# A stack of four graph layers: second propagate stage with the normalization inside it, last two stages joined

## The chip, the cores and the metric

One NeuronCore of one Trainium2 chip runs the whole program. The metric is the device time of one execution in microseconds. Matrices are worked in tiles of 128 rows; 2048 rows are 16 tiles (`T` = 16), worked in pairs (`G` = 8). SP, ACT and POOL name the queues of SyncE, ScalarE and GpSimd; PE is TensorE and DVE is VectorE.

## The reference, cut to what matters

`x` is 2048 x 512, `adj` 2048 x 2048 and nearly empty. `ln` is a layer norm, `relu` a maximum with zero.

```python
h = relu(ln(x))
# layer 0: two steps, R = row-normalized (adj + I)
for s in range(2):
    A  = softmax of the largest logits of each row (kept until their sum is 0.9 of the row's)
    Xf = R @ Xf
    Xa = A @ Xa
    Z += Xf @ U1[s] + Xa @ U2[s]
x  = x + ln(h + Z) * gamma + beta            # x1
h  = relu(ln(x))
x  = x + adj @ (h @ weight) + bias           # x2; the product h @ weight is the support
h  = relu(ln(x))
x  = x + layer2(h)                           # x3; where the verdict of the fast path holds, layer2(h) is h
h  = relu(ln(x))
x  = x + elu(attention(h, adj) @ W_out + b_out)   # 16 heads over the 3 nearest entries of a row
```

Every matrix product is made of three half-precision products (high x high, high x low, low x high), so a 128 x 128 by 128 x 512 product of single precision is three matmuls. That is the helper `product`.

## The kernel before

The stages run one behind the other, each in a block of its own with semaphores, and `stage_done` puts a barrier of all engines behind it. Within a stage every engine has a hand-written order of instructions and waits on counting semaphores.

`stage_head` (lines 1235 to 1550) makes `h`, the first queries and keys, the products with `U1`, and loads and splits the later weights. It also stores `h` in DRAM (`m.nat[H1]`, L1306). `stage_first` does the first step of layer 0, `stage_second` (L1873) the second.

**Second propagate stage.** SP loads the turned `Xa` (`xt`, 4 MB in four parts, L1933), two panels of `R` and `xb`. The projections (`queries`, `weighed`) run from 629 us to 660 us. Then PE makes logits for tiles 0 to 3 between the first 8 of 16 `values` (`Xa @ U21`, 12 matmuls each, copied out by ACT and DVE as `xw`), then 16 `begin_y` (h + `Xa @ U20`, 14 matmuls each, `h` loaded from DRAM two tiles at a time), then logits 4 and 5. DVE does the first pair's selection while PE does `begin_y`.

Eight passes follow, each for a pair of tiles t, t+1. On PE: turn the selected exponentials (`turn_e`), `rows` (R times `xb`, 50 matmuls a tile, in quarters), `leave_rest`, logits for tiles two pairs ahead, and `attend` (48 matmuls a tile). The selection of the largest entries of a pair is a chain over three engines: ACT takes the exponential and counts entries above a guess (`probe`, four activations of 128 x 2048 for a pair, two probes a pair); POOL refines the guess by steps on 128 x 2 values (`guess`, `newton` twice, `leave_room`, the last of which raises `searched`); DVE cuts below the guess (`cut_below`, L1146), gathers and sorts the largest (`gather_top`, `sort_top`), settles ties (`settle`) and cuts the tile (`cut_e`, L1226). PE's `turn_e` waits for `cut_e`. ACT's order in pass p is: split pair p-1, `probe(p+1, 1)`, two exponentials, `probe(p+2, 0)`; for p = 1 it is `probe(2, 0)`, two exponentials, `probe(2, 1)`, `probe(3, 0)`, and only then the split of the next pair.

The sums `y` go to DRAM tile by tile (L1959).

**Finishing stage.** `stage_finish` (L2302) loads `y` and `x` again and for each tile does two normalizations and the support. The split of `h` into high and low (`o_split`) ends on POOL (L2424), and PE turns it and multiplies by the weight (`o_s`). On POOL a tile costs two powers, three or four 128 x 512 operations (L2414, L2420, L2424).

**Adjacency stage.** `stage_layer1` (L2452) multiplies the panels with the support (48 matmuls a tile), adds `x1`, makes `x2`, `x3` and the rows of the table for the last layer, and stores `x2` and `x3` in DRAM on ACT's queue. At its end a verdict is computed. POOL issues the first 6 of 48 gathers. `nc.values_load` reads the verdict, and the last stage `stage_near` (L2735) is under `nc.If`. That one issues 18 more gathers on POOL ahead of the first subtraction `z_turned` (L2789), which PE's output product `z_z` waits for.

## Time and profile before

| | |
|---|---|
| time, median of 3 runs | 1730.4 us (1729.33 to 1732.52) |
| time of the profiled execution | 1733.82 us |
| its span | 1732.0 us |
| PE busy | 1453.3 us (84%), 7547 instructions |
| DVE busy | 1159.6 us (67%) |
| ACT busy | 644.7 us (37%) |
| POOL busy | 576.3 us (33%) |
| mean granted clock of PE | 0.935 |
| DMA | 209.79 MB |

The span runs from the first to the last instruction of the profiled execution; its time is 1.8 us more. The median is 3.4 us under the profiled time. A PE that is busy 84% of the span need not be what sets the end in every stretch, so the stretches are read one by one.

### The profile page before, as it was taken

To read this page: it belongs to the slowest core of one execution; us is meant where nothing else is said; L and a number is where in the kernel's file an instruction comes from. 1 tells how busy PE (TensorE), PEld (TensorE's weight loads), DVE (VectorE), ACT (ScalarE), POOL (GpSimd) and SP (SyncE) were. 2 spreads that over 40 slices of the span, in tenths; PEclk is the share of its full clock that TensorE was granted. 3 is DMA by queue.
4 is the path that set the end of the run, shared out by engine and by line. 5 is a ranking of instruction groups with operands and counts; after the bars stand their busy time and mean duration, and the time that the engine had idled before them with its cause. 6 is when DMAs were issued, how large, how long until landed. Compare 5 with 4: busy or idle time off the path is not lost. (4 is left out here: it accounts for less than half of the span.)

```text
span 1732.0 us, 22552 instructions
## 1 busy us (share of the span) xinstructions
PE 1453.3 (84%) x7547; PEld 724.1 (42%) x7547; DVE 1159.6 (67%) x3041; ACT 644.7 (37%) x916; POOL 576.3 (33%) x1286
## 2 busy tenths in 40 slices
PE   5887769999999968887669999999545799996596
PEld 3543235444455433333324444444222344443364
DVE  4664688888889515555748988993166367667594
ACT  4643424434343215626265445511044222222132
POOL 2322413322233001604434543500077332221771
PEclk9999879999999989998879999999869999998798
DMA  4754444355433061140111111221331255451662
GB/s 167 266 184 145 158 170 163 120 174 176 146 135 110 25 250 55 61 146 25 37 37 63 47 43 68 74 73 49 113 118 61 83 180 185 174 201 65 199 221 75
DMA packets 67552, 209.79 MB, mean 121 GB/s; under 512 B 8418, under 2 KB 8418, under 8 KB 54372
## 3 DMA queue, kind: packets, MB, share of 16 engines
q1 hardware_dynamic: 53316, 176.28, 29.5%
q10 hardware_dynamic: 10272, 19.01, 2.9%
q0 software_dynamic: 3840, 12.98, 2.6%
q8 instruction: 61, 1.00, 0.2%
q14 instruction: 63, 0.52, 0.1%
HBM read 146.25 MB, written 62.00 MB: 120 GB/s over the span
## 5 line engine op out<-in xcount | busy, mean ns | idle before, releaser
L1133 DVE TENSOR_REDUCE p_table<-p_logits 128x1 f32<-128x2048 f32 x32 | 73.2, 2286 | 79.8 <-PE p_logits L2015 69.7
L1152 DVE MAX8 p_cand<-p_below 128x8 f32<-128x64 f32 (+1 forms) x832 | 121.6, 225 | 2.9
L986 POOL TENSOR_SCALAR p_table<-p_table 128x2 f32<-128x2 f32 x16 | 8.0, 502 | 313.6 <-ACT p_e L963 229.7
L171 PE MATMUL l_o<-sup,late_panel 128*128 128x512 f16 x256 | 97.0, 379 | 1.7 <-PEq L2323 1.7
L171 PE MATMUL p_out_a<-xa,p_et 128*128 128x512 f16 x256 | 97.0, 379 | 1.6 <-ACT p_a L1719 1.6
L171 PE MATMUL p_out_r<-p_xb,p_panel 128*128 128x512 f16 x256 | 97.8, 382 | 0.0
L172 PE MATMUL p_out_r<-p_xb,p_panel 128*128 128x512 f16 x256 | 97.8, 382 | 0.0
L173 PE MATMUL p_out_r<-p_xb,p_panel 128*128 128x512 f16 x256 | 97.6, 381 | 0.0
L171 PE MATMUL p_out_r<-xv,panel 128*128 128x512 f16 x256 | 97.4, 380 | 0.0
L172 PE MATMUL p_out_r<-xv,panel 128*128 128x512 f16 x256 | 97.3, 380 | 0.0
L173 PE MATMUL p_out_r<-xv,panel 128*128 128x512 f16 x256 | 97.1, 379 | 0.0
L173 PE MATMUL p_out_a<-p_xw,p_room 128*128 128x512 f16 x256 | 97.0, 379 | 0.0
L172 PE MATMUL p_out_a<-xa,p_et 128*128 128x512 f16 x256 | 97.0, 379 | 0.0
L173 PE MATMUL p_out_a<-xa,p_et 128*128 128x512 f16 x256 | 97.0, 379 | 0.0
L171 PE MATMUL p_out_a<-p_xw,p_room 128*128 128x512 f16 x256 | 97.0, 379 | 0.0
L172 PE MATMUL p_out_a<-p_xw,p_room 128*128 128x512 f16 x256 | 97.0, 379 | 0.0
L173 PE MATMUL l_o<-sup,late_panel 128*128 128x512 f16 x256 | 97.0, 379 | 0.0
L172 PE MATMUL l_o<-sup,late_panel 128*128 128x512 f16 x256 | 97.0, 379 | 0.0
L2144 ACT ACTIVATE p_unused<-p_room,p_table 128x2048 f16<-128x2048 f32 x32 | 64.2, 2007 | 56.3 <-POOL p_table L1024 55.8
L1048 POOL TENSOR_SCALAR p_table<-p_table 128x2 f32<-128x2 f32 x16 | 13.4, 839 | 188.5 <-ACT p_unused L2147 188.3
L963 ACT ACTIVATE p_e<-p_logits,p_table 128x2048 f32<-128x2048 f32 x16 | 31.5, 1967 | 118.6 <-DVE p_table L1138 118.6
L1170 DVE MAX8 p_top<-p_cand 128x8 f32<-128x256 f32 (+1 forms) x208 | 70.3, 379 | 6.5
(398 smaller groups left out, 3828.1 us busy)
## 6 DMA issues: line engine op xcount, KB each, us to landing
raw_panel<-in_adj_panels SPq DMA_DIRECT2D x16, 1024.0 KB, 6.5
first_row<-in_adj SPq DMA_DIRECT2D x16, 1024.0 KB, 6.8
panels<-panel SPq DMA_DIRECT2D x16, 1024.0 KB, 9.1
p_panel<-panels SPq DMA_DIRECT2D x16, 1024.0 KB, 4.9
late_panel<-panels SPq DMA_DIRECT2D x16, 1024.0 KB, 5.2
n_adj_row<-in_adj SPq DMA_DIRECT2D x8, 1024.0 KB, 5.8
y<-p_u SPq DMA_DIRECT2D x32, 256.0 KB, 2.0
near<-in_adj SPq DMA_DIRECT2D x8, 1024.0 KB, 8.1
```

The lines of the kernel that those rows point to most:

```text
L171: pe.matmul(out, ah, bh, start=start and i == 0, stop=False)
L172: pe.matmul(out, ah, bl, start=False, stop=False)
L173: last = pe.matmul(out, al, bh, start=False, stop=stop and i == n - 1)
L963: act.activation(self.e[:, t % (2 * self.E)], self.ps_l[:, :], ACT.Exp, bias=self.val["neg_max"][:, par, b:b + 1], scale=L, accum_out=self ...
L986: pool.tensor_scalar(v["goal"], v["total"], P_TOP, None, ALU.mult)
L1048: pool.tensor_scalar(v["count"], v["sign"], 0.5, N / 2, ALU.mult, ALU.add).then_inc(self.guessing, 1)
L1133: dve.tensor_reduce(self.val["row_max"][:, par, b:b + 1], self.ps_l[:, :], AX.X, ALU.max)
L1152: dve.max(self.cand[:, b, g], self.below[:, b, g * self.width:min(N, (g + 1) * self.width)])
L1170: dve.max(self.top[:, b, eight], self.cand[:, b].rearrange("p g k -> p (g k)"))
L2144: act.activation(unused[:, :], source, ACT.Relu, bias=bias, scale=1.0, accum_out=sel.val["over"][:, p % 3, b:b + 1]).then_inc(sel.probed, 1)
```

## The change

- **Memory and head.** `xa` (`h`), one `panel` tile and a 64 KB `room` are kept through the second stage; `room` holds by turns the adjacency rows, exponentials, `xt`, the support `sup` and `x1s`. The head doesn't store `h` any more (16 stores gone), the second stage doesn't load it.
- **Start of the second stage.** The first two of four parts of `xt` are loaded at the end of the first stage.
- **Order of the second stage.** `begin_y(t)` and `values(t)` alternate, with logits 0 to 5 between them; the selection of pair 0 on DVE, and both probes of pairs 0 and 1, lie beside them. ACT has both probes of pair p+1 in pass p, half by half, with the exponentials between.
- **Norm inside.** The layer norm of pair p-2 lies in pass p: DVE's add gives the row sum, ACT squares and scales, POOL shifts, takes the root, and does two 128 x 512 operations a tile. `x1` of tiles 0 to 9 goes to DRAM and comes back into `room`.
- **Support behind it.** The second normalization, turn and support product follow the last `attend` in the same block, in the tile order `order`, the first four tiles prepared before.
- **Last stages.** `stage_layer1` and `stage_near` are one block `stage_tail`. There is a `stage_done` ahead of it (there was none between `stage_finish` and `stage_layer1`); the `nc.If` around the last stage is gone, the verdict is read afterwards for the slow path alone. `x2` and `x3` are not stored. POOL issues three groups of 6 gathers, then does the subtractions of a group before the next group's gathers. At the end of the adjacency part the last turn comes behind `sequence` of the tile before.

```diff
@@ stage_first, SP
+                sp.wait_ge(row_summed, T)
+                for c in range(2):
+                    for b in range(2):
+                        sp.wait_ge(turned_stored[b], 32 * (c + 1))
+                    sp.dma_start(m.xt[:, 4 * c:4 * c + 4].rearrange("p t k n -> p t (k n)"),
+                                 m.turned[XA1, 4 * c:4 * c + 4].rearrange("t p n -> p t n")).then_inc(xt_loaded, 16)
@@ stage_second, PE
-                for t in range(4):
-                    logits_of(t)
-                    values(2 * t)
-                    values(2 * t + 1)
-                for t in range(8, T):
+                for t in range(T):
+                    if t < 4:
+                        logits_of(t)
+                    if t == 5:
+                        logits_of(4)
+                    if t == 8:
+                        logits_of(5)
+                    begin_y(t)
                     values(t)
-                for t in range(T):
-                    begin_y(t)
-                logits_of(4)
-                logits_of(5)
...
+                for i in range(T + 1):
+                    if i < T:
+                        turn_h2(i)
+                    if i:
+                        support(i - 1)
@@ stage_second, ACT, pass p
+                    if p > 1:
+                        square(l)
+                        square(l + 1)
+                    probe(p + 1, 0, 0)
+                    probe(p + 1, 0, 1)
+                    if p > 1:
+                        norm(l)
+                        norm(l + 1)
                     if q < T:
                         sel.exponential(act, q)
+                    probe(p + 1, 1, 0)
+                    probe(p + 1, 1, 1)
+                    if q < T:
                         sel.exponential(act, q + 1)
-                    if p == 1:
-                        probe(2, 1)
-                    if p:
-                        probe(p + 2, 0)
@@ stage_second, POOL, pass p
+                    if p > 1:
+                        center(two(l))
+                        shift_x(l)
+                        shift_x(l + 1)
+                        spread(two(l))
                     sel.newton(pool, p + 1, 0)
+                    if p > 1:
+                        dress(l)
+                        dress(l + 1)
                     sel.newton(pool, p + 1, 1)
                     sel.leave_room(pool, p + 1)
                     if p + 2 < G:
                         sel.guess(pool, p + 2)
@@ stage_second, DVE, ahead of the passes
+                sel.cut_below(dve, 0)
+                values(8)
+                sel.gather_top(dve, 0)
+                values(9)
+                sel.gather_top(dve, 1)
+                values(10)
...
+                sel.settle(dve, 0)
+                values(14)
+                sel.cut_e(dve, 0, 0)
+                sel.cut_e(dve, 0, 1)
+                values(15)
@@ stage_tail (was stage_layer1), PE
-                    turn(t - 2)
+                    if t <= T:
+                        turn(t - 2)
                     sequence(t - 3)
+                    if t == T + 1:
+                        turn(t - 2)
@@ stage_tail, POOL
-                gather(pool, m, 0)
+                for g in range(3):
+                    gather(pool, m, g)
+                for g in range(G):
+                    for b in range(2):
+                        pool.wait_ge(h_copied, 2 * g + b + 1)
+                        pool.tensor_tensor(turned4[:, g % 2, b, 1].rearrange("p c n -> p (c n)"), hidden[:, b],
+                                           turned4[:, g % 2, b, 0].rearrange("p c n -> p (c n)"), ALU.subtract).then_inc(h_low, 1)
+                    if g + 3 < G:
+                        wait(pool, h_ready, 2 * g)
+                        gather(pool, m, g + 3)
@@ gnn_stack
-                    held, m.sems = m.sems, []
-                    fast_holds = nc.values_load(m.verdict[0:1, 0:1].bitcast(I32))
-                    with nc.If(fast_holds > 0):
-                        stage_near(nc, m, a, out_view)
-                        m.stage_done()
+                    stage_tail(nc, m, a, out_view)
+                    m.stage_done()
```

The new functions of the second stage that these orders call, in short (`l` = 2p - 4, the pair whose norm is in pass p):

```python
def square(t):      # ACT, behind centered(t) from POOL
    act.activation(unused[:, 0:D], y[:, t % 4], ACT.Square, bias=ln_mean[:, t:t + 1], scale=1.0 / SX, accum_out=ln_square[:, t:t + 1])
def norm(t):        # ACT, behind scaled(t) from POOL
    act.activation(y[:, t % 4], y[:, t % 4], ACT.Identity, bias=ln_shift[:, t:t + 1], scale=ln_scale[:, t:t + 1])
def shift_x(t):     # POOL
    pool.tensor_tensor(x[:, t % 2], x[:, t % 2], beta, ALU.add)
def dress(t):       # POOL, behind normed(t)
    pool.tensor_tensor(y[:, t % 4], y[:, t % 4], gamma, ALU.mult)
    pool.tensor_tensor(x1_at(m, t) if t >= direct else y[:, t % 4], y[:, t % 4], x[:, t % 2], ALU.add)
def low_h2(i):      # POOL, split of h for the support
    pool.tensor_tensor(split[:, i % 4, 1], h2[:, i % 2], split[:, i % 4, 0], ALU.subtract)
```

## Rows read from the trace of the kernel before

**Rows 1.** Windows by stage: window, length, busy time of each engine, clock, DMA.

```profile
616.90:659.70 42.80, 25.10 (x105) 10.66 (x106) 13.08 (x24) 10.90 (x15) 0.10 (x1) 0.78 0.84 307
659.70:794.30 134.60, 108.26 (x464) 45.56 (x464) 68.33 (x190) 62.89 (x76) 41.46 (x172) 0.92 0.21 67
794.30:1237.60 443.30, 406.16 (x1968) 197.27 (x1968) 327.09 (x1122) 184.64 (x244) 150.25 (x517) 0.96 0.14 51
1237.60:1370.00 132.40, 62.42 (x320) 28.77 (x320) 69.26 (x193) 52.01 (x80) 80.32 (x80) 0.79 0.28 94
1370.00:1592.60 222.60, 217.68 (x1088) 101.90 (x1088) 151.79 (x305) 52.40 (x79) 61.32 (x64) 0.98 0.47 170
1592.60:1636.50 43.90, 14.09 (x101) 13.25 (x100) 24.39 (x60) 6.08 (x13) 26.15 (x28) 0.69 0.60 180
1636.50:1718.60 82.10, 82.10 (x496) 52.36 (x496) 59.05 (x87) 30.08 (x46) 46.80 (x39) 0.98 0.51 161
```

**Rows 2.** Timeline of TensorE (start, duration, engine, instruction, idle before), second stage.

```profile
629.39 0.61 PE L171 MATMUL p_logits<-p_room,w 128*128 128x512 f16 x1 [12.50 <-DMA p_room<-turned]
...
794.34 0.88 PE L2027 MATMUL p_logits<-ident,p_room 128*128 128x128 f32 x3 [5.46 <-ACT p_room L963]
...
881.31 0.61 PE L2035 MATMUL p_logits<-p_room,minus_ident 128*128 128x512 f16 x1 [28.24 <-ACT p_room L2128]
...
897.01 0.38 PE L171 MATMUL p_out_a<-p_xw,p_room 128*128 128x512 f16 x1
...
907.16 0.38 PE L173 MATMUL p_out_a<-p_xw,p_room 128*128 128x512 f16 x1
```

**Rows 3.** Windows, one for each pass of the second stage.

```profile
984.88:1038.82 53.94, 51.89 (x253) 24.93 (x253) 48.10 (x163) 28.64 (x37) 25.02 (x86) 1.00 0.17 59
...
1142.35:1189.87 47.52, 47.52 (x237) 23.51 (x236) 40.19 (x154) 8.21 (x16) 0.00 (x0) 1.00 0.19 67
```

**Rows 4.** Groups of VectorE's instructions in the pass from 931.24.

```profile
L1146 DVE SCALAR_TENSOR_TENSOR p_below<-p_room,p_table 128x2048 f32<-128x2048 f32 x2 | 4.6, 2350 | 0.1
...
L1133 DVE TENSOR_REDUCE p_table<-p_logits 128x1 f32<-128x2048 f32 x2 | 4.6, 2285 | 3.0 <-PE p_logits L2015 3.0
```

**Rows 5.** Groups of ScalarE's instructions in the same pass.

```profile
L2147 ACT ACTIVATE p_unused<-p_room,p_table 128x2048 f16<-128x2048 f32 x5 | 10.0, 2003 | 0.2
...
L2128 ACT CAST p_room<-p_logits 128x512 f16<-128x512 f32 x8 | 4.1, 594 | 1.6 <-PE p_logits L2027 1.6
```

**Rows 6.** Timeline of POOL, the search of one pair of tiles.

```profile
902.83 0.19 POOL L1048 TENSOR_SCALAR p_table<-p_table 128x2 f32<-128x2 f32 x1 [16.96 <-ACT p_unused L2147]
...
913.68 0.19 POOL L1127 TENSOR_TENSOR p_table<-p_table 128x2 f32<-128x2 f32 x1
...
936.85 2.29 POOL L1048 TENSOR_SCALAR p_table<-p_table 128x2 f32<-128x2 f32 x1 [3.35 <-ACT p_unused L2147]
```

**Rows 7.** Tiles of the finishing stage (count, duration in ns), and TensorE's timeline there.

```profile
L2420 POOL TENSOR_TENSOR x1s<-o_y,o_gamma x16: 1260/1262/1268, 1253.3 to 1349.8; 128x512 f32<-128x512 f32 x16
...
L2384 DVE TENSOR_TENSOR x1s<-x1s,o_x x16: 680/693/1625, 1254.5 to 1352.1; 128x512 f32<-128x512 f32 x16
...
L2424 POOL TENSOR_TENSOR o_split<-o_h,o_split x16: 1147/1152/1159, 1263.4 to 1361.4; 128x512 f16<-128x512 f32 x16
...
  PE o_bank L182: 68.4, 14
...
1276.09 0.61 PE L182 MATMUL o_bank<-ident,o_split 128*128 128x128 f16 x8
```

**Rows 8.** Timeline of TensorE and POOL, end of the adjacency stage and last stage.

```profile
1583.97 1.03 PE L182 MATMUL l_bank<-ident,l_split 128*128 128x128 f16 x8 [3.33 <-POOL l_split L2665]
...
1599.48 1.23 POOL L2731 DMA_INDIRECT near<-table,near_index  x1 [15.57 <-DMA table<-l_row]
...
1619.47 13.22 PE L2800 MATMUL z_h<-ident,near 128*128 128x128 f32 x96 [21.14 <-DVE near L2888]
...
1636.47 0.39 PE L2809 MATMUL z_z<-z_bias,z_level 33*128 33x512 f16 x1 [3.77 <-POOL z_turned L2789]
```

More of the change, by code:

```diff
@@ L1166, in sort_top, with sort_rounds @@
         dve.tensor_tensor(self.prefix[:, :, 0], self.m.check[:, 0, self.s, pair], v["goal"], ALU.subtract)
-        for r in range(self.M // 8):
+    def sort_rounds(self, dve, first, last):
+        for r in range(first, last):
             eight = slice(8 * r, 8 * r + 8)
@@ L1966, in _ @@
+                sp.wait_ge(a_ready, T)
+                for i in range(4, 8):
+                    load_x1(i)
+                sp.wait_ge(x1_stored, 16 * direct)
+                sp.wait_ge(late_panel, 32)
             @block.tensor
@@ new lines, in relu @@
+                def relu(i):
+                    if i < T:
+                        act.wait_ge(scale_made, i + 1)
+                        wait(act, h2_low, i - 1)
+                        if i == 0:
+                            act.wait_ge(sel.cut, T)
+                        act.activation(h2[:, i % 2], x1_at(m, order[i]), ACT.Relu, bias=shift[:, i:i + 1], scale=scale[:, i:i + 1]).then_inc(h2_made, 1)
+                        act.wait_ge(h2_made, i + 1)
+                        wait(act, turn_ready, i - 3)
+                        act.copy(split[:, i % 4, 0], h2[:, i % 2]).then_inc(h2_high, 1)
@@ L2172, in _ @@
-                probe(1, 0)
-                for t in range(T):
+                probe(0, 1, 0)
+                begin_y(5)
+                values(5)
+                probe(0, 1, 1)
+                sel.exponential(act, 4)
+                begin_y(6)
+                values(6)
+                probe(1, 0, 0)
+                begin_y(7)
+                values(7)
+                probe(1, 0, 1)
+                sel.exponential(act, 5)
+                for t in (8, 9):
+                    begin_y(t)
+                    values(t)
@@ L2193, in _, with step @@
+                for i in range(T + 1):
+                    if i < T:
+                        turn_copy(i)
+                        relu(i + 4)
+                    if i == 0:
+                        square(T - 1)
+                    if i == 1:
+                        norm(T - 1)
+                    if i:
+                        high_s(i - 1)
             @block.gpsimd
             def _(pool):
+                steps = Tally()
+                two = lambda t: slice(t, t + 2)
+                def step(operation):
+                    operation.then_inc(ln_step, 1)
+                    pool.wait_ge(ln_step, steps.next())
@@ L2464, in stage_layer1 @@
-def stage_layer1(nc, m, a):
+                values(4)
+                sel.peak(dve, 4)
+                for t in range(5, 8):
+                    values(t)
+                sel.peak(dve, 5)
+                sel.cut_below(dve, 0)
[3 more added lines that the diff above has]
+                sel.gather_top(dve, 1)
+                values(10)
+                sel.sort_begin(dve, 0)
+                sel.sort_rounds(dve, 0, 2)
+                values(11)
@@ new lines, in _ @@
+                add_a(T - 3)
+                for i in range(4):
+                    moments_of(i)
+                scales(0, 4)
+                add_r(T - 2)
+                moments_of(4)
+                moments_of(5)
+                scales(4, 2)
+                dve.drain()
+                add_a(T - 2)
+                for i in range(6, 10):
+                    moments_of(i)
+                scales(6, 4)
+                add_r(T - 1)
+                dve.drain()
+                add_a(T - 1)
@@ L2544, in _ @@
                 last.then_inc(spread, 1)
+                pe.wait_ge(bias_low, 1)
+                pe.wait_ge(m.tail_loaded, 16)
+                for g in range(G + 1):
+                    if g < G:
+                        turn_near(g)
+                    if g:
+                        output(g - 1)
             @block.vector
@@ new lines, in weigh_near @@
+                def weigh_near(g):
+                    dve.wait_ge(exp_made, g + 1)
+                    dve.tensor_reduce(total[:, :, :], weight[:, :, :, :].rearrange("p b k h -> p b h k"), AX.X, ALU.add)
+                    dve.drain()
+                    dve.reciprocal(inv[:, :, :], total[:, :, :])
+                    dve.drain()
+                    dve.tensor_tensor(weight[:, :, :, :], weight[:, :, :, :], inv[:, :, :].unsqueeze(2).broadcast_to(shape), ALU.mult)
+                    dve.drain()
+                    for b in range(2):
+                        rows = near[:, g % NEAR_BUFS, b, :, 0:D].rearrange("p k (h d) -> p k h d", d=DH3)
+                        for k in range(K):
+                            last = dve.tensor_tensor(rows[:, k], rows[:, k], weight[:, b, k].unsqueeze(2).broadcast_to([P, HEADS3, DH3]), ALU.mult)
+                        last.then_inc(weighted, 1)
```

974 lines of the change are left out of this document (474 added, 500 removed).

## The prediction

> **What bounds the kernel now.** I read the windows by stage first, then the idle time before TensorE's instructions, then the pass in which both search and product run. The reader is to see [rows 1] that PE is full in the adjacency stage (217.7 of 222.6 us) and at the end of the last stage, nearly full in the eight passes (406.2 of 443.3), and far from full in four places: the projections (25.1 of 42.8), the `values` stretch (108.3 of 134.6), the finishing stage (62.4 of 132.4) and the hand-over to the last stage (14.1 of 43.9). Those are what the change can empty. The single idle times [rows 2, 8] say what ends each: 12.50 us for the DMA of `xt`, 28.24 us in pass 2 for ACT's split behind a probe, 21.14 us for the gathers, 3.77 us for POOL's subtraction `z_turned`. In the finishing stage PE waited 68.4 us for POOL's `o_split` in 14 turns [rows 7]: POOL is its bound (80.3 us busy of 132.4 for 16 tiles, [rows 1]), started only behind the last pass.
>
> The sum is made against the profiled execution, 1733.8 us (span 1732.0); the median, 1730.4, is 3.4 us less, and I scale by their ratio at the end.
>
> **Part 1, start of the second stage: -8.5.** Two of four parts of `xt` are loaded behind the first stage, so the first projection no longer waits for the DMA. About 4 of the 12.50 us stay: the other engines' work starts that much later than PE's wait begins. Bounds: 0 (the load ends no sooner) to -12.5. Parts 3 and 4 have the time of the first projections to land.
>
> **Part 2, values and begin_y: 134.6 -> 106, -28.6.** The matmuls stay the same 464; at the pitch of `attend`, (907.16 - 897.01) / 47 = 0.216 us [rows 2], they are 100 us, and 108.3 were busy before. What ends last is the selection of pair 0, which pass 1 (`turn_e`) needs. Its chain: logits, peak and exponential of three tiles at 7.3 us each (2.3 of peak [rows 4], 2.0 of exponential, the rest DVE statistics and logits) let ACT begin `probe(0,0)` at 25; four activations with their accumulator reads are 4 x 2.15 = 8.6 [rows 5]; then an exponential and four copies (4.6), `probe(0,1)` and two copies (9.8), so 48.7; POOL from the end of the probe to `searched` 11.0 ([rows 6]: 902.83 to 913.87), 59.7; then DVE: two cuts 4.7 [rows 4], gathers 8.4, sort 15.5, settle 9.8, eight value lows 5.5 between them, the first `cut_e` 2.3: 46.2, so 105.9. I take 106; below it is PE's own 101.5, above it 120 (each DVE piece waits once for PE's `values` ahead of it, and POOL's steps lengthen when DVE runs, [rows 6]).
>
> **Part 3, eight passes: 443.3 -> 408, -35.3.** The 28.24 us idle time goes: `guess(2)` comes before the passes, and no probe of the pair after stands ahead of the split. Three kinds of passes stay. Passes 1 to 5 have logits, search and, from pass 2 on, the norm. PE's work is 47.5 [rows 3] plus 16 logits matmuls of 0.216: 51.0. DVE's is 54.0 less 3.0 of waiting for logits [rows 3, 4]: 51, its norm part small (the row sum falls out of the add). ACT gets squares and norms of two tiles, four 128x512 activations of 0.6 [rows 5], between split, probes and exponentials; the exponential of the first tile then ends at 29.4, where PE wants its logits bank at 28.1, which makes PE's pass 52.4. The new waits stand at bad places: ACT's squares wait for POOL's `centered` with both probes queued behind them, and POOL's `shift_x` waits for a load of `x` with `newton` behind it; each is free as long as its releaser, done in the pass before (the load) or a few us earlier (`centered`), is in time. I take 53 for each of five passes and 47.7 for the three without logits, as the last ones now: 265 + 143. The norm on POOL is new in these passes: six 128x512 operations of 1.26 [rows 7], 7.6 us, beside a search that has 11.0 at the second probe. The search's end, `searched(p+1)`, I put at 49 after the pass's start (probes end at 38, POOL 11), and DVE wants it at 51.5 or later, as its cut of the next pair is the last thing of its pass. Bounds for a pass: 51 (PE alone) to 59.
>
> What of it DVE and POOL cost each other is seen in two rows: POOL's tiny operation of 0.19 us took 2.29 while DVE's cut ran [rows 6], and DVE's add of 0.69 took 1.63 in the finishing stage while POOL had a 128x512 one [rows 7]. If each of the six new POOL operations delays DVE by its whole length, a pass is 7.6 longer, over seven passes 53 us; if they fall beside instructions with one operand, nothing. DVE's cuts with two operands in SBUF are 4 x 2.35 = 9.4 of some 52 us [rows 4], so I expect one or two collisions a pass, 1 to 2 us, inside DVE's slack against PE. The Trainium skill (SBUF — State Buffer, "Who interferes with whom") states this as an exclusive lock: a DVE instruction with two SBUF inputs and a GpSimd instruction that reads SBUF shut each other out for the whole instruction. By that rule and the worst order of the instructions the sum would be 53 us higher; the trace's 0.19 against 2.29 agrees with the lock itself.
>
> **Part 4, support: 132.4 -> 58.5, -73.9.** The first normalization and its loads of `y` and `x` are gone from behind the passes. A tile now costs PE a turn of 0.61 [rows 7] and 12 matmuls, 3.2 us; ACT five operations less the norm, about 2.5; POOL 1.15 (`o_split`'s successor, [rows 7]); DVE one add. So PE is the bound: 16 x 3.2 = 51.2, a start of 1.7 (four tiles are prepared beside the last `attend`), 2 of drain behind the last copy, and the last pair's norm, put at the end of `order`, hidden by the twelve tiles ahead of it: 57. The barrier ahead of the adjacency stage is new, 1.5. Bounds: 54 (all started early) to 85 (POOL with 2.4 operations a tile and a late start of 20).
>
> **Part 5, tail: -14.1.** PE's last turn (1583.97, waited 3.33 for the split [rows 8]) comes behind the sequence, and the table's last rows are written earlier by about 4, so the first gather behind them goes at 1595.5 and not 1599.48. The wait there is for the table's rows by DMA, which remains. Ahead of POOL's first subtraction stand 18 gathers of 1.25 [rows 8] where there were 24, so it is done at 1595.5 + 22.6 and some 2 for itself, 1620.4. On PE, output(0) stands behind the near products of two groups of 6.6 (13.2 for their 96 matmuls, [rows 8]), the first of which can begin at 1611, when the first group's six gathers have landed and DVE has weighed them: 1624.3, later than the subtraction and so the one that counts. It was 1636.47: -12.2; PE falls less long idle before it, which returns 2 of the 82.1 us of [rows 1] (granted 0.69 there before). Bounds: -8 (the three groups still hold back the subtraction) to -16.
>
> **Part 6, the rest: 0.** Sixteen stores of `h`, its loads, the stores of `x2` and `x3` and the branch go. They lie under a full PE (DMA share 0.47 in the adjacency stage, [rows 1]) or cost one read of a register: 0 to -3. The last stage is no longer behind a branch on a verdict; were DMA the cover that holds them, each would cost its own transfer of 1 to 2 us.
>
> **Sum.** -8.5 - 28.6 - 35.3 - 73.9 - 14.1 = -160.4: 1573.4 profiled, times 1730.4 / 1733.8 = **1570 us**.
>
> **Rivals.**
> *A. The search chain becomes the bound of the pass.* Both probes of a pair now lie in one pass, with squares and norms around them, and POOL has 7.6 us of new operations on its queue between guess and newton. For it: POOL's waits of 17.0 for ACT's probe [rows 6], and operations that stretch from 0.19 to 2.29; against it: PE idles only a few us in a pass now [rows 3]. If `searched` comes 6 us later than DVE's turn, it adds 6 x 7 = 42: about 1610. Chance 0.15.
> *B. The support stays bound by POOL or starts late.* POOL does split and, for the last tiles, the whole norm; at its present 80.3 / 16 = 5.0 a tile [rows 1] and a first split 13 behind the last pass, the stretch is 93 and not 58.5: about 1605. For it: [rows 7], 68.4 us of waits. Chance 0.11.
> *C. ScalarE switches tables.* The square may be in another set than the exponential; the trace's only table load took 1.28 us. Two a pass: 2 x 1.28 x 7 = 18, about 1588. Against it: one load served exponentials, copies and relu together. Chance 0.05.
> *D. Slower than before.* The change takes away 160 us. One mechanism undoes it: `newton(p+1)` on POOL stands behind `shift_x`, which waits for ACT's squares and for `x` from DRAM, and DVE's cut stands behind that. If this ring makes the chain long enough, DVE's selection begins only at 76 in place of 51 or so: it takes more than 23 us a pass, over seven passes, to be at 1730. The ring's own work sums to 38 + 11 + 7.6 = 57, so this needs a wait that no row shows. Chance 0.02.
> *The forecast* has 0.66 (own range 1556 to 1590), 0.01 is left for no change. A change of 0.2%, 3.5 us, is about what a measurement of this kernel can tell. Faster 0.97, same 0.01, slower 0.02. The range goes from 1556, the forecast with parts 2 and 3 at their low bounds, to 1612, so that A, B and C are in it.
>
> **What would show it right or wrong** in the profile after: idle time before the first projection near 4 us; first matmul of pass 1 about 106 us behind the last projection; no idle time over 10 us in a pass, passes of 53 and 47.7; 58 us from the last `attend` to the first adjacency matmul, PE busy 90% there; from the first gather to the first `z_z` 29 us. I am wrong if PE idles for `cut_e` in each pass (A), if it waits for `split` in the support (B), if ACT's row has table loads (C), or if the values stretch ends on a copy and not on DVE's selection.

## The result and the profile after

The changed kernel takes 1562.7 us (median, 1560.6 to 1563.1) against 1731.5 us of the kernel before on the same chip: a ratio of 0.902, 95% interval 0.8997 to 0.9041. The forecast was 1570 with a range of 1556 to 1612. The profiled execution has a span of 1560.4 us, 171.6 less than before; of this the forecast gave 160.4.

The windows by stage of the changed kernel (window, length, busy time of PE, its weight loads, DVE, ACT and POOL with instructions, clock, DMA share, GB/s), cut at the same events as [rows 1]: projections, values, the eight passes, support, adjacency, hand-over in three pieces.

```profile
615.66:649.71 34.05, 24.95 (x104) 10.60 (x105) 13.08 (x24) 10.90 (x15) 0.10 (x1) 0.87 0.80 293
649.71:754.93 105.22, 102.77 (x464) 45.76 (x464) 65.15 (x187) 62.16 (x76) 48.49 (x200) 0.98 0.12 43
754.93:1154.93 400.00, 398.20 (x1968) 195.39 (x1969) 345.78 (x1176) 213.71 (x297) 228.42 (x581) 1.00 0.23 80
1154.93:1209.23 54.30, 49.33 (x321) 25.87 (x320) 17.91 (x40) 34.14 (x59) 19.27 (x21) 1.00 0.06 20
1209.23:1427.44 218.21, 215.03 (x1088) 100.76 (x1088) 148.78 (x297) 51.01 (x79) 61.38 (x66) 1.00 0.36 134
1427.44:1436.70 9.26, 0.80 (x3) 0.21 (x3) 8.36 (x23) 2.35 (x4) 0.00 (x0) 0.61 0.23 88
1436.70:1452.10 15.40, 0.00 (x0) 0.03 (x1) 5.31 (x18) 0.28 (x1) 12.05 (x12) 0.50 0.66 184
1452.10:1466.80 14.70, 13.51 (x97) 13.18 (x97) 11.86 (x25) 3.69 (x8) 11.76 (x12) 0.84 0.62 165
1466.80:1560.40 93.60, 80.46 (x497) 52.05 (x496) 65.69 (x93) 32.13 (x48) 50.01 (x41) 0.96 0.42 129
```

Read against [rows 1], and with the hand-over of before cut at 1599.48, 1619.47 and 1636.47 [rows 8]:

| stretch | before | after | change | forecast |
|---|---|---|---|---|
| up to the end of the first stage | 616.9 | 615.7 | -1.2 | 0 |
| projections | 42.8 | 34.1 | -8.8 | -8.5 |
| values, begin_y | 134.6 | 105.2 | -29.4 | -28.6 |
| eight passes | 443.3 | 400.0 | -43.3 | -35.3 |
| finishing stage, now support | 132.4 | 54.3 | -78.1 | -73.9 |
| adjacency | 222.6 | 218.2 | -4.4 | |
| its end to the first gather | 6.9 | 9.3 | +2.4 | |
| first gather to first near product | 20.0 | 15.4 | -4.6 | |
| near product to `z_z` | 17.0 | 14.7 | -2.3 | |
| `z_z` to the end | 95.5 | 93.6 | -1.9 | |
| the last five together | 362.0 | 351.2 | -10.8 | -14.1 |

PE stands now at 91% of the span. The idle times of TensorE in the changed kernel (timeline: start, duration, instruction, idle before it and what ended it), those that answer to [rows 2, 8]:

```profile
619.55 0.59 PE L171 MATMUL p_logits<-room,w 128*128 128x512 f16 x1 [3.89 <-PEq L96]
...
649.71 0.58 PE L2088 MATMUL p_logits<-k_high,qw 128*128 128x512 f16 x1 [5.02 <-DVE qw L2467]
...
754.93 0.33 PE L2101 MATMUL p_logits<-ident,room 128*128 128x128 f32 x1 [2.45 <-DVE room L1228]
...
937.88 0.39 PE L2088 MATMUL p_logits<-k_high,qw 128*128 128x512 f16 x1 [0.45 <-ACT room L963]
...
1209.23 0.38 PE L171 MATMUL l_all<-room,panel 128*128 128x512 f16 x1 [2.59 <-PEq L96]
...
1452.10 0.55 PE L2714 MATMUL l_all<-ident,near 128*128 128x128 f32 x1 [15.57 <-DVE near L2843]
...
1466.80 0.39 PE L2723 MATMUL l_all<-panel 33*128 33x512 f16 x1
```

The 12.50 of [rows 2] is 3.89, the 5.46 ahead of pass 1 is 2.45, the 28.24 is gone. What is left in a pass is 0.45 us in front of the logits, waiting for ScalarE's exponential. The 21.14 of [rows 8] is 15.57, the 3.77 is none.

The passes one by one (windows of the changed kernel): the first, one with logits and norm, and the first without logits. They answer to [rows 3].

```profile
754.93:805.97 51.04, 51.04 (x253) 25.12 (x254) 48.16 (x163) 28.98 (x36) 15.92 (x62) 1.00 0.27 99
909.17:960.76 51.59, 51.14 (x253) 24.95 (x252) 48.71 (x166) 31.79 (x42) 35.70 (x96) 1.00 0.21 72
1012.37:1059.89 47.52, 47.52 (x238) 23.49 (x237) 44.89 (x155) 27.90 (x38) 33.03 (x84) 1.00 0.31 111
```

A pass with search and norm takes 51.59 us, PE busy 51.14 of it. The forecast had 53; the passes without logits came at 47.5, the forecast 47.7.

Where the search stands in that pass is seen in the timelines of POOL, VectorE and ScalarE (L2369 is `center`, L2252 a square, L1048 the end of the wait for a probe, L1127 raises `searched`, L1228 is `cut_e`, L1146 `cut_below`):

```profile
921.43 0.21 POOL L2369 TENSOR_SCALAR p_ln_mean<-p_ln_total 128x2 f32<-128x2 f32 x1
...
934.62 0.19 POOL L1048 TENSOR_SCALAR p_table<-p_table 128x2 f32<-128x2 f32 x1 [5.72 <-ACT p_unused L2245]
...
946.99 0.27 POOL L1048 TENSOR_SCALAR p_table<-p_table 128x2 f32<-128x2 f32 x1 [2.27 <-ACT p_unused L2245]
...
955.38 2.24 POOL L1113 TENSOR_SCALAR p_table<-p_table 128x2 f32<-128x2 f32 x1
...
957.71 2.69 POOL L1115 TENSOR_TENSOR p_table<-p_table,minus_one 128x2 f32<-128x2 f32 x1
...
961.94 0.20 POOL L1127 TENSOR_TENSOR p_table<-p_table 128x2 f32<-128x2 f32 x1
```

```profile
955.20 2.35 DVE L1228 SCALAR_TENSOR_TENSOR room<-p_below,check,room 128x2048 f32<-128x2048 f32 x1
...
957.48 2.35 DVE L1228 SCALAR_TENSOR_TENSOR room<-p_below,check,room 128x2048 f32<-128x2048 f32 x1
...
962.16 2.35 DVE L1146 SCALAR_TENSOR_TENSOR p_below<-room,p_table 128x2048 f32<-128x2048 f32 x1 [1.41 <-POOL p_table L1127]
```

```profile
924.05 0.76 ACT L2252 ACTIVATE p_unused<-p_u,p_ln_mean 128x512 f16<-128x512 f32 x1
```

`searched` comes at 961.94, 52.8 us behind the start of the pass at 909.17, where the forecast had 49. Two of POOL's tiny steps, 2.24 and 2.69 us, lie beside VectorE's two cuts of 2.35 us. Undisturbed, a step like the first takes 0.19 [rows 6]; the second takes 0.72 in the run with six POOL additions (below), where no cut lies beside it:

```profile
918.87 0.72 POOL L1115 TENSOR_TENSOR p_table<-p_table,minus_one 128x2 f32<-128x2 f32 x1
```

VectorE waits 1.41 us for `searched`. PE does not see it: the `cut_e` that it waits for next ended at 957.5, and PE turns that tile at 960.76.

### The profile page after: what moved, and what is told of

Its sections match the earlier page's. It is cut to its first block and busy times, and to the rows that moved or that the text cites. A ratio compares the mean times of both kernels' runs of the same rounds, so it can differ in the third digit from the quotient of the medians.

```text
span 1560.4 us, 22311 instructions
## 1 busy us (share of the span) xinstructions
PE 1422.4 (91%) x7547; PEld 717.7 (46%) x7547; DVE 1125.8 (72%) x2939; ACT 654.3 (42%) x948; POOL 601.4 (39%) x1320
## 5 line engine op out<-in xcount | busy, mean ns | idle before, releaser
L171 PE MATMUL p_out_a<-xa,room 128*128 128x512 f16 x512 | 194.4, 380 | 1.6 <-ACT p_a L1728 1.6
L173 PE MATMUL p_out_a<-xa,room 128*128 128x512 f16 x512 | 194.3, 380 | 0.0
L172 PE MATMUL p_out_a<-xa,room 128*128 128x512 f16 x512 | 194.3, 380 | 0.0
L963 ACT ACTIVATE room<-p_logits,p_table 128x2048 f32<-128x2048 f32 x32 | 62.7, 1960 | 139.3 <-DVE p_table L1138 139.3
L986 POOL TENSOR_SCALAR p_table<-p_table 128x2 f32<-128x2 f32 x16 | 12.1, 759 | 277.2 <-ACT room L963 276.6
L171 PE MATMUL l_all<-room,panel 128*128 128x512 f16 x256 | 97.2, 379 | 2.6 <-PEq L96 2.6
L173 PE MATMUL p_out_r<-p_xb,panel 128*128 128x512 f16 x256 | 97.2, 380 | 0.0
L172 PE MATMUL l_all<-room,panel 128*128 128x512 f16 x256 | 97.2, 380 | 0.0
L172 PE MATMUL p_out_r<-p_xb,panel 128*128 128x512 f16 x256 | 97.2, 380 | 0.0
L173 PE MATMUL l_all<-room,panel 128*128 128x512 f16 x256 | 97.2, 380 | 0.0
L171 PE MATMUL p_out_r<-p_xb,panel 128*128 128x512 f16 x256 | 97.1, 379 | 0.0
L2226 ACT CAST room<-p_logits 128x512 f16<-128x512 f32 x64 | 32.8, 600 | 115.5 <-PE p_logits L2101 115.5
L1146 DVE SCALAR_TENSOR_TENSOR p_below<-room,p_table 128x2048 f32<-128x2048 f32 x32 | 73.9, 2345 | 7.1 <-POOL p_table L1127 6.9
L171 PEld LDWEIGHTS p_out_a<-xa,room 128*128 128x128 f16 x512 | 50.0, 98 | 62.6 <-ACT p_a L1728 2.5
L173 PEld LDWEIGHTS p_out_a<-xa,room 128*128 128x128 f16 x512 | 50.0, 98 | 60.5
L172 PEld LDWEIGHTS p_out_a<-xa,room 128*128 128x128 f16 x512 | 50.0, 98 | 60.1
```

Source lines behind the costliest of these rows:

```text
L171: pe.matmul(out, ah, bh, start=start and i == 0, stop=False)
L172: pe.matmul(out, ah, bl, start=False, stop=False)
L173: last = pe.matmul(out, al, bh, start=False, stop=stop and i == n - 1)
L963: act.activation(self.e[:, t % (2 * self.E)], self.ps_l[:, :], ACT.Exp, bias=self.val["neg_max"][:, par, b:b + 1], scale=L, accum_out=self ...
L986: pool.tensor_scalar(v["goal"], v["total"], P_TOP, None, ALU.mult)
L1146: dve.scalar_tensor_tensor(out=self.below[:, b], in0=self.e[:, i], scalar=self.val["t"][:, par, b:b + 1], in1=self.e[:, i], op0=ALU.is_lt, ...
```

## The experiments

Differences of less than 3 us can't be read from the medians: the stretch ahead of the first `turn_e` in the first stage, which only the last of them changes, ends between 227 and 233 us from one profiled execution to the next. Such differences are read below from the lengths of stretches. Where an edit doesn't touch them, the passes and the support repeat within 0.1 us, values and the last stage within 0.6, the time from the first near product to `z_z` within 0.8, the projections within 1. The adjacency part took 219.9 instead of 218.2 us in three of the runs (PE busy 216.7 for the same 1088 matmuls, granted clock 0.99 for 1.00); this is left out of account.

**Undo the early load of `xt`.**

```diff
@@ stage_first, SP
-                for c in range(2): ... sp.dma_start(m.xt[:, 4 * c:4 * c + 4] ...
@@ stage_second, SP
-                load_xt(2)
-                load_xt(3)
+                for c in range(4):
+                    load_xt(c)
```

> All four parts of xt are loaded at the start of the second stage again, everything else as in the changed kernel (1562.7 us, span 1560.4). Theory (the load ended the wait before the first projection, and it is now hidden behind the first stage's last matmuls): the idle time before the first projection goes from 3.9 back to about 12.5 us and the time rises by 8 to 9, to about 1571. Rival (the wait would have been covered by other work anyway, the gain of this window has another cause): within 2 us of 1562.7.

Measured: 1571.4 us, +8.7. The idle time ahead of the first projection in this run:

```profile
628.63 0.61 PE L171 MATMUL p_logits<-room,w 128*128 128x512 f16 x1 [11.94 <-DMA room<-turned]
```

It is 11.9 for 3.9. So the load is worth 8 us, and the 3.9 that stay are spent at the block's start.

**A probe ahead of the split.**

```diff
@@ stage_second, ACT
+                    if p != 2:
                         probe(p + 1, 0, 0)
                         probe(p + 1, 0, 1)
...
+                    if p == 1:
+                        probe(3, 0, 0)
+                        probe(3, 0, 1)
```

> In pass 1 the first probe of pair 3 is put ahead of the split of pair 1 on ScalarE, as the kernel before had it; pass 2 leaves it out at its new place. Theory (the 28 us hole of the kernel before was this order: the probe waits for POOL's guess, and that for DVE's peaks and the whole search of pair 2): PE's idle time at its first split in pass 2 comes back with 20 to 30 us, the time is 1580 to 1592. Rival (the hole was made by something else, such as four probes of pair 1 and 2 lying late in the values stretch): under 9 us, the length of the probe itself, so below 1572.

Measured: 1578.9 us, +16.2; the passes 418.2 for 400.0. TensorE's timeline of pass 2:

```profile
824.79 0.61 PE L2109 MATMUL p_logits<-room,minus_ident 128*128 128x512 f16 x1 [15.78 <-ACT room L2226]
```

ScalarE in the same run, and in the kernel before (L1024 is the last step of POOL's guess):

```profile
815.73 2.00 ACT L2242 ACTIVATE p_unused<-room,p_table 128x2048 f16<-128x2048 f32 x1 [23.18 <-POOL p_table L1024]
```

```profile
872.32 2.00 ACT L2144 ACTIVATE p_unused<-p_room,p_table 128x2048 f16<-128x2048 f32 x1 [26.54 <-POOL p_table L1024]
```

The hole is back at its old place, behind the same wait: ScalarE stood 23.2 us (26.5 before) for POOL's guess of pair 3 and did 8.6 us of probes, and only then split. PE's part of it is 15.8 of 28.24 us, more than the 9 of the rival and less than the 20 I had expected. So the order is shown as the cause of the larger part; what made the other 12 us was not separated (pair 2's own search started later in the kernel before, too).

**A longer search.** Six or twelve 128x512 additions on POOL:

```diff
@@ stage_second, POOL, passes 2 to 7
                     sel.newton(pool, p + 1, 1)
+                    if p > 1:
+                        late_work(6)        # and 12
                     sel.leave_room(pool, p + 1)
```

> Six more 128x512 additions on POOL (7.6 us) directly ahead of leave_room in passes 2 to 7: each search ends 7.6 us later. Theory (a ring of two passes: searched, DVE's cut to its cut_e 47.4, turn_e, splits, probes, searched 53; it closes in 100.4 us where PE takes 103.2, so 2.8 are slack): (100.4 + 7.6) / 2 = 54.0 a pass, +2.4 in some six passes, +14 in all: 1577. Rival 1 (the search is paid in full in each pass): +7.6 x 6 = +45, 1608. Rival 2 (the search lies free): +0.

> Twelve such additions, 15.2 us. By the ring of two passes: (100.4 + 15.2) / 2 = 57.8 a pass, +6.2 in six passes, +37: 1600. Paid in full: +91, 1654. Free: +0.

Measured: 1588.1 (+25.5) and 1621.9 (+59.2); the eight passes 426.8 and 463.5 us for 400.0. Both forecasts by a ring of two passes were too low. From one `searched` to the next it is 56.4 us with six additions and 63.1 with twelve. What the additions took is in POOL's timeline (one row groups six, with six; twelve, with twelve), followed for the run with six by the shortest, median and longest of all 36 in ns, and by VectorE's second cut beside them:

```profile
906.06 10.48 POOL L2366 TENSOR_TENSOR w<-w 128x512 f32<-128x512 f32 x6
```

```profile
1099.20 17.18 POOL L2366 TENSOR_TENSOR w<-w 128x512 f32<-128x512 f32 x12
```

```profile
L2366 POOL TENSOR_TENSOR w<-w x36: 1037/1039/3060, 849.7 to 1116.3; 128x512 f32<-128x512 f32 x36
```

```profile
912.53 3.11 DVE L1228 SCALAR_TENSOR_TENSOR room<-p_below,check,room 128x2048 f32<-128x2048 f32 x1
```

Six take 10.5 us and twelve 17.2. Undisturbed, one takes 1.04 and the next begins 1.12 behind it, so six would be 6.7 and twelve 13.4 us; the expectations had 1.27 each, as POOL's additions of two different tiles take, while these read one tile twice. In each of the two rows two of the additions lie beside VectorE's two cuts and take 2.97 each, and the second cut takes 3.11 for 2.35. Take the additions away and 45.9 us stay in both (56.4 - 10.5, 63.1 - 17.2). The 63.1 is seen in two rows of `searched` of the run with twelve:

```profile
994.96 0.19 POOL L1127 TENSOR_TENSOR p_table<-p_table 128x2 f32<-128x2 f32 x1
...
1058.14 0.19 POOL L1127 TENSOR_TENSOR p_table<-p_table 128x2 f32<-128x2 f32 x1
```

So the ring closes within one pass, and the chain of waits of the run with twelve names it (engine and line, what it waited for, us in total, times, longest):

```profile
DVE p_below L1146 <- POOL p_table L1127: 47.0, 4, 12.6
...
PE p_logits L2088 <- ACT room L963: 31.0, 3, 11.9
ACT p_unused L2252 <- POOL p_ln_mean L2374: 29.4, 3, 11.4
POOL p_table L1048 <- ACT p_unused L2245: 21.7, 6, 5.0
```

ScalarE's square (L2252) waits for POOL's `ln_mean`, which stands behind `leave_room` and the guess; both probes stand behind the square, and so does the exponential for which PE waits ahead of its logits. That is a ring of POOL and ScalarE alone: center, square, probe, newton, probe, newton, leave_room, guess. In the changed kernel the cuts that there fell beside the additions fall beside two steps of the ring, which take 4.9 for 0.9 us (rows above), so its ring is 45.9 + 4.0 = 49.9 where PE takes 51.6: 1.7 us of slack a pass. Its trace shows a slack of this size: `center` is done at 921.6, and the square begins at 924.05, when the splits are done, 2.4 later.

**The norm's operations off POOL.**

```diff
@@ stage_second, POOL: shift_x, dress (tiles 0 to 9)
-                    ... x[:, t % 2], x[:, t % 2], beta ...
+                    ... x[:, t % 2, 0:2], x[:, t % 2, 0:2], beta[:, 0:2] ...
```

> POOL's 128x512 operations of the norm in passes 2 to 6 (the addition of beta to x, the product with gamma and the addition of x for tiles 0 to 9) are cut to two columns each, so this part of the norm is left out and the output changes; the waits stay. Six operations of 1.27 us a pass leave POOL. Theory (they lie in POOL's waits for ScalarE's probes and in the slack of the search's ring): 1561 to 1563, passes of 51.6 as before. Rival (they cost a part of each pass, by POOL's queue or by shutting out VectorE): passes of 50 to 51, 1555 to 1559.

The kernel leaves out nearly all of `beta`, `gamma` and the added `x` for these tiles, so its output is wrong. Measured: the eight passes 400.01 us for 400.00 (1559.1 us in all; its first stage's first turn came 4.6 us sooner). The six operations cost nothing where they lie. They would cost once the slack of some 2 us is used up, as the two runs before show.

**Four groups of gathers ahead.**

```diff
@@ stage_tail, POOL
-                for g in range(3):
+                for g in range(4):
                     gather(pool, m, g)
```

> POOL issues four groups of 6 gathers ahead of its first subtraction, as the kernel before had it, and not three. Theory: the first subtraction, done at 4.1 us before PE's first output product wants it, comes 7.5 later; PE waits about 3.4 there, and the time is 3 to 4 longer, 1566. Rival 1 (the order of the gathers was worth most of the 12 us that the hand-over to the last stage lost): +7.5 or more, 1570. Rival 2 (PE has other work): +0.

Measured: 1562.9 us. TensorE's timeline at the first output product:

```profile
1464.07 0.39 PE L2723 MATMUL l_all<-panel 33*128 33x512 f16 x1 [3.15 <-POOL panel L2941]
```

PE waits 3.15 us for the subtraction, where it waited 3.77 in [rows 8], but the stretch from the first near product to there is 16.2 for 14.7: +1.5. The near products of the second group, which wait 1.2 us in the changed kernel, came without a wait. The order of the gathers is worth about 1.5 us, 31.7 against 30.1 from the first gather to `z_z`. In the kernel before, with this same order, it was 37.0 [rows 8]; the other 5.3 come from what else was removed there, see the run with the late bias.

**The last turn first.**

```diff
@@ stage_tail, PE
-                    if t <= T:
-                        turn(t - 2)
+                    turn(t - 2)
                     sequence(t - 3)
-                    if t == T + 1:
-                        turn(t - 2)
```

> The last turn of the adjacency part comes ahead of the sequence of the tile before, as in the kernel before. Theory: PE waits there 3 us for POOL's split instead of working 2.6 us of products, so the last sequence ends about 1.2 to 2.6 later and the first gather with it: 1564 to 1565. The prediction had put 4 us on it. Rival: VectorE's five last tiles, not PE, set the end of the table, and the time stays within 0.5 of 1562.7.

Measured: 1562.8 us. The adjacency part is 222.1 for 218.2, with PE's old wait in it:

```profile
1423.65 0.34 PE L182 MATMUL l_all<-ident,l_split 128*128 128x128 f16 x3 [3.27 <-POOL l_split L2920]
```

From its end to the first gather it is 6.6 for 9.3. Together +1.2: both theory and rival hold in part. PE ends 3.9 sooner by the change: 2.2 are idle time, and 1.7 are matmuls behind the wait of 3.27, which ran at a granted clock of 0.51 for 3.1 us. But VectorE still has the scores of five tiles to make, and gives 2.6 of it back.

**Three times the split on POOL.**

```diff
@@ stage_second, POOL, low_h2
+                    for _ in range(2):
+                        step(pool.tensor_tensor(split[:, i % 4, 1], h2[:, i % 2], split[:, i % 4, 0], ALU.subtract))
```

> POOL does the split of each tile of the support three times (3.45 us a tile for 1.15; PE takes 3.03). Theory (PE bounds the support stretch, POOL has 1.9 us to spare a tile): POOL becomes the bound, 16 x 3.45 + its start gives 3.45 - 3.03 = 0.4 a tile, +7, and its first two splits are up to 5 later: 1567 to 1575. Rival (the stretch is bound by the chain of engines for a tile, not by the busiest one): +2.3 on each tile, +37, 1600.

Measured: 1578.0 us; the support stretch 69.3 for 54.3, +15.0. TensorE's timeline shows one of its waits for POOL:

```profile
1182.63 0.34 PE L182 MATMUL p_logits<-ident,p_below 128*128 128x128 f16 x3 [2.66 <-POOL p_below L2399]
```

It lies between the two: 37 us more on POOL cost 15. Of these 9.7 are idle time of PE, and 5.3 are the same matmuls taking longer (PE busy 54.7 for 49.3, granted clock 0.93 for 1.00). With one split, no such wait is there; the support is bound by PE (49.3 of 54.3 busy), and POOL has under 2 us a tile to spare.

**A second barrier.** `m.stage_done()` twice behind the second stage.

> A second barrier of all engines between the support and the adjacency part, empty of work. Theory: PE's wait of 2.59 us there grows by the price of one barrier, about 1 to 1.5 us (the estimate of the prediction), 1564; rival: a barrier costs all of the 2.6 us that PE stood there, 1565.3.

Measured: 1559.3 us, the wait ahead of the first adjacency product:

```profile
1203.68 0.38 PE L171 MATMUL l_all<-room,panel 128*128 128x512 f16 x1 [2.92 <-PEq L96]
```

It is 2.92 for 2.59: an empty barrier costs 0.33 us. The other 2.3 I put down to the copy and the subtraction behind the last product, which were not taken out. Both numbers that I had expected were too high.

**Pair 0's search later.** `late_work(8)` ahead of `leave_room(pool, 0)`: eight of the additions, 9.0 us in the trace and not the 10.2 that I had expected.

> Eight more 128x512 additions on POOL (10.2 us) ahead of the leave_room of pair 0, in the values stretch. Theory (the selection of pair 0 ends this stretch, as PE waited 2.46 us for its cut): pass 1 begins later by 10 us, or by more if VectorE's later selections are pushed too, 1572 to 1574. Rival (PE's own matmuls set the stretch, the chain has slack of several us): +5 or less.

Measured: 1568.0 us; the values stretch 112.7 for 105.2 (+7.5), the passes 402.0 (+2.0, all of it PE's busy time, 400.2 for 398.2), so +9.5 for 9.0; the median shows only 5.3 of it, since what lies ahead of the values was 3.8 us shorter in its profiled execution. PE waits for the cut:

```profile
758.91 0.48 PE L2101 MATMUL p_logits<-ident,room 128*128 128x128 f32 x1 [5.51 <-DVE room L1228]
```

The selection of pair 0 ends this stretch, as the prediction's chain had it; PE's own work ends only 2.45 us sooner.

**The bias late.**

```diff
@@ stage_tail, ACT (and VectorE's subtraction behind scores(0))
-                act.activation(b_out[0:1, :], raw_bias[0:1, :], ACT.Copy, scale=32.0).then_inc(bias_high, 1)
...
                 exp_scores(0)
+                act.activation(b_out[0:1, :], raw_bias[0:1, :], ACT.Copy, scale=32.0).then_inc(bias_high, 1)
```

> The three copies of b_out on ScalarE and the subtraction on VectorE stand behind the first exponential and the first scores again, as in the kernel before, where the block of the last stage began behind the branch. Theory (the 4.6 us by which the first near product now comes sooner behind the first gather are the branch's late start of the block, 2.1, and this bias chain, 2.5): from the first gather to the first near product 15.4 becomes 17.9 us, and the time is 1 to 2.5 longer, 1564 to 1565. Rival: the bias chain is hidden there too, +0, and the branch alone was the 4.6.

Measured: from the first gather to the first near product 18.0 for 15.4, +2.6, and 1.4 less in the next stretch; 1559.4 us in all. The same waits stood in the kernel before (timeline of VectorE):

```profile
1611.07 0.45 DVE L2903 TENSOR_SCALAR z_mask<-near_value 128x48 f32<-128x48 f32 x1 [11.19 <-PEq L2498]
...
1611.86 0.26 DVE L2863 TENSOR_TENSOR z_score<-near,score 128x96 f32<-128x96 f32 x1
...
1615.62 0.68 DVE L2909 TENSOR_TENSOR z_bias<-z_hidden,z_bias 1x512 f16<-1x512 f32 x1 [2.17 <-ACT z_bias L2850]
```

There the sixth gather of the first group had been issued by 1607; VectorE was held by the end of the block, the read of the verdict and the branch until 1611.07 and made the mask and the scores then, and it waited 2.17 us for the bias ahead of the weights. In the changed kernel it is ready when the rows land:

```profile
1446.97 0.31 DVE L2818 TENSOR_TENSOR l_score<-near,score 128x96 f32<-128x96 f32 x1 [8.91 <-DMA near<-table,near_index]
...
1448.97 0.26 DVE L2834 TENSOR_REDUCE l_total<-l_weight 128x32 f32<-128x96 f32 x1 [0.35 <-ACT l_weight L2980]
```

Of the 4.6 us the bias chain explains 2.6. The other 2.0 are in the trace of the kernel before: the last rows of its first group landed at 1609.8, the scores began at 1611.86, where the changed kernel begins them as the rows land. Between the two lie the end of the block (until 1610.3), the read of the verdict (0.5 us), the branch, and the mask.

The same stop held POOL, and with it the subtraction that `z_z` waited for. POOL's queue in the kernel before (L2498 is the end of the block; each gather is followed 1.25 us later by the next elsewhere):

```profile
1606.02 0.95 POOL L2731 DMA_INDIRECT near<-table,near_index  x1 [0.30 <-issue]
1610.96 0.52 POOL L2779 MEMSET z_bias<- 128x512 f16 x1 [3.99 <-POOLq L2498]
...
1611.82 0.95 POOL L2731 DMA_INDIRECT near<-table,near_index  x1 [0.15 <-issue]
```

The seventh gather comes 5.8 us behind the sixth, so 4.5 us were lost in the queue that decided `z_z` there. This is most of the 5.3 us by which the run with four groups is faster than the kernel before. The branch was not put back by itself.

**A version to beat both.**

```diff
@@ stage_first, PE, p == 1
+                        rows(t, 0)
+                        rows(t, 1)
                     turn_e(t - 2)
@@ stage_tail, VectorE
+                rank(1)
                 for t in range(T):
+                    if t == T - 1:
+                        weigh(t - 4)
+                        score(t - 4)
                     add_support(t)
...
-                    if t % 2 == 0:
-                        rank(t + 1)
+                    if t % 2 and t + 2 < T:
+                        rank(t + 2)
...
-                for t in range(T - 5, T):
+                for t in range(T - 4, T):
```

> A version to beat both: in the first stage both halves of rows(2) are put into PE's idle time of 27 us ahead of the first turn_e; in the tail VectorE's eight ranks (4.6 us each) go one tile earlier, the first into its wait for the first product, so that the scores of tile 11 come ahead of the last tile and only four are left at the end. Expected: -5.3 for the second half of rows(2), which stood behind the second turn (the first half covered a wait that stays), and -2.8 for one tile less of weigh and score behind the last sequence: 1554.6. Rival: the first stage's passes are set by the selection on VectorE, which nothing makes earlier, and only the -2.8 shows: 1560.

Measured: 1558.8 us, ratio 0.9013 (0.9000 to 0.9025) against the kernel before. The windows of the adjacency part and of the time from its end to the first gather:

```profile
1209.28:1426.61 217.33, 215.03 (x1088) 100.90 (x1088) 150.44 (x301) 51.14 (x79) 61.41 (x66) 1.00 0.36 134
1426.61:1433.95 7.34, 0.80 (x3) 0.21 (x3) 6.59 (x19) 2.35 (x4) 0.00 (x0) 0.70 0.29 111
```

They are 217.3 + 7.3 for 218.2 + 9.3: -2.8, as worked out; of it -0.9 in the adjacency part and -1.9 behind it. The moved rows gave 0.1: PE's idle time of 27 us became 12.2, 1.8, 7.3 and 1.5, and the passes behind came no sooner, as VectorE's selection sets them. By the stretches that it changes this version is 2.9 us faster than the changed kernel; by the ratios alone (0.9013 and 0.9019, with overlapping intervals) that is not shown.

## Why the prediction was right

**Where it holds.** The time lies 0.5% under the forecast. The first two of five terms hit within 0.8 us, the next two were 8.0 and 4.2 too small, the fifth 3.3 too large. Part 1: 8.5 forecast, 8.8 by the windows, 8.0 by its undoing. Part 2: the stretch was to end 106 us behind the projections on VectorE's cut, and it does at 105.2; holding back that search by 9.0 gave 9.5. The passes without logits came at 47.5 of 47.7. The slower-than-before rival and the tables' one never showed.

**Part 2, partly by luck.** The chain was the right one, but its pieces were not all right: 25 + 8.6 + 4.6 + 9.8 is 48.0 and not the 48.7 of the text. The second probe ended at 49.7, `searched` came at 60.9 instead of 59.7, and VectorE's part from there to the end of the first `cut_e` took 44.3 instead of 46.2.

**Part 3, the size of a pass.** The step that missed is the exponential's wait: ScalarE was to hold PE by 1.3 us and I rounded the pass up to 53. The wait is 0.45, the pass 51.6; over five passes that is 7.6 of the 8.0 us missed here. The search was later than I put it (52.8 for 49), because POOL's steps met VectorE's cuts, and it cost nothing, because PE wants the cut 3 us later than VectorE makes it. Rival A's mechanism is real and near, but its place is not VectorE's turn: it is ScalarE's square behind `center`, some 2 us from deciding. That is the ring of rival D. Its work was summed there to 57 us, more than the 53 that the forecast gave the pass; by the two runs it is 49.9. From six additions to twelve the ring grew by 6.7 and the eight passes by 36.7. Rival A's price was too high for this: a ring of 56.4 us made 26.8 us and one of 63.1 made 63.5, that is 4.8 and 11.5 in some five and a half passes, not in seven.

The Trainium skill (SBUF — State Buffer, "Who interferes with whom") has it that a VectorE instruction with two SBUF inputs and a GpSimd instruction that reads SBUF shut each other out. The traces agree in both directions: POOL's steps took 2.24 and 2.69 us beside cuts of 2.35, and a cut took 3.11 beside POOL's additions. What the worst order would have cost, 53 us, didn't come; without the six 128x512 operations the passes were as long as with them.

**Part 4, the support.** PE bounds it, as forecast, and the ends of both sides were seen: with POOL at three splits it costs 15 more. The term was 4.2 too small. Half of that is a slip: 51.2 + 1.7 + 2 is 54.9 and not 57. For the barrier's 1.5 there was no row; it costs 0.33. A tile took 3.03 us of PE and not 3.2, 2.7 for 16 tiles, and start and drain took 1.8 more than the 3.7 put down.

**Part 5 and 6, the tail.** Here the total was near (-10.8 for -14.1) and the reasons were wrong. The 12.2 of part 5 hold 4.0 for the last turn, which brings 1.2, as VectorE's five tiles take 2.6 back. The other 8.2, from 37.0 to 28.8 us between the first gather and `z_z`, stood on the order of the gathers. Measured it is 30.1, and 31.7 with POOL's old order put back: the order brings some 1.5 and not 8.2. On PE the output stands behind the near product of the second group, which waits for its own gathers and for VectorE's weights; with the old order, this wait vanished and the one for the subtraction came. The other 5.3 came with the end of the block, the branch and the bias chain behind it, which had stopped POOL's queue for 4.5 us and kept the first near product back by 4.6. So the failed step is part 6's zero for the branch, "They lie under a full PE" or "cost one read of a register": the read took 0.5 us, but the end of the block ahead of it held the engines where PE was idle. That the total was near is luck in part: the forecast let the first near product begin 15.5 us behind the first gather (1595.5 to 1611) where it had been 20.0, and gave no cause for this. It is 15.4. From `z_z` to the end it is 1.9 less, as forecast, with PE busy 80.5 us for 82.1.

## What to carry to other kernels

Where one engine is full, give the ring of the others a number: lengthen it on purpose, by two amounts, and the length of the pass tells the ring's own period and the slack. A wait of 3 us at the path's end is not worth 3 us until it is known what comes last after it; the order of the gathers and of the last turn gave 1.5 and 1.2 us where 8 and 4 were read off. The end of a block and the work at the next one's start (masks, a bias, a branch) are free only if no engine is held up there: ask for each engine and for each queue of transfers, not for PE.

## What the runs showed of the hardware

An empty barrier of all engines costs 0.33 us between two full blocks. A POOL addition of 128x512 that reads one tile twice took 1.04 us alone and 2.97 beside VectorE's cuts, and the cut took 3.11 for 2.35 (rows above). The indirect transfers of the tail are issued 1.25 us apart whatever the order, and the last rows of the first group of six are there 10.3 us behind its first issue. A block's end with such transfers under way held all engines in the kernel before until 1610.3 us; the last of the rows had landed at 1609.8. Behind a wait of 3.27 us TensorE's granted clock was 0.51 for 3.1 us in the run with the last turn first.
